# Convolution pieces moved, identity turned at two places, and attention heads packed in two tiles instead of three

## The chip, the cores and the metric

The kernel runs on one core of one Trainium2 chip. The metric is the device time of one launch in microseconds, the median of the runs. The engines are TensorE (PE, the matrix engine; its weight loads are listed as PEld), VectorE (DVE), ScalarE (ACT), GpSimd (POOL) and SyncE (SP, which only issues transfers here).

## The reference

The input is 32 images of 128 tokens and 192 features. Five layers follow one another, and the last four are added to what goes into them:

- a depthwise convolution with 7 taps along the tokens, a product with a 192 x 192 matrix, a layer norm and a relu;
- an attention of 12 heads in which queries and keys are the normalised input scaled per head, causal, whose values are the input less an average embedding, with an output matrix of 2304 x 192;
- a feed-forward layer 192, 768, 192 with exact GELU, and for the first six rows of each tensor a small mixture of experts instead;
- an attention of 12 heads of 16 features with weights and biases per head, no mask, and an output matrix with a bias;
- a second feed-forward layer.

The change touches the first, the second and the fourth. The fourth is, for one image:

```
xh = layernorm(h).reshape(n, 12, 16)
q, k, v = split(einsum('nhd,hde->nhe', xh, W_qkv) + b_qkv)
p = softmax(q k^T / sqrt(192))
h = h + (p v).reshape(n, 192) @ W_out + b_out
```

## The kernel before

The program is four phases that run one after the other: `mixing_phase` (convolution and the first attention), `feed_forward_phase` 0, `attention_phase` (the second attention) and `feed_forward_phase` 1. Every engine has its own hand-written list of work, and semaphores connect them; each engine takes its list strictly in order. Only the activations `h` for all 32 images stay in SBUF throughout.

**Mixing phase.** Images are convolved in runs: run 0 is images 0 and 1, run 1 is images 2 and 3, and from then on a run is four images. A run is a first tap on ScalarE (L575, `tap0`) and twelve pieces on VectorE (L329, `convolve(run, lo, hi)` does the pieces from lo to hi; pieces alternate between the two halves of the features, L339). When all twelve are done, TensorE may make the pointwise product of the run's images (L644, `pointwise`, waits at L645). Ahead of the loop over images there is a hand-written opening. VectorE's is L480 to L529: it finishes run 0 and two pieces of run 1, then goes through the layer norms of images 0 and 1 (`ln1_a`, `ln1_b`, `ln2_a`, `ln2_b`), squares the head weights (L501 to L504), scales the keys (L385, `scale_0`), computes the low parts of the output matrix (L511, L513), and takes the row maxima of image 0 in three blocks (L388, `row_max`) with pieces of run 1 between them. `inverse_sum` (L397) follows, for which GpSimd waits to normalise the probabilities (L288). GpSimd also computes the reciprocal roots of the norms (L274, L278) and the products of the second half of the features (L282). In the layer norms VectorE has to wait for other engines several times: for the pointwise product of image 1 before `ln1_a(1, 1)` (L353), and for ScalarE's relu before `ln2_a(1, 1)` (L368). TensorE's opening is L770 to L779: pointwise products of images 0 and 1, the transposes of image 0 (L666), its scores (L677), the transposes of image 1, the value products of image 0 (L713 to L717, after VectorE's L513), and the pointwise product of image 2.

**Attention phase.** It is a software pipeline over steps t from -5 to 34. In step t TensorE does in this order (L1690 to L1710): the scores of image t+1 (L1598), the transposed scores of image t (L1613), the weighted sum of image t-1 (L1624), the transposes of image t+3 (L1638), the projection to queries of image t+2 (L1648), the turning back of the weighted sum of t-1 (L1657), the transposes of the row maxima of t+1 (L1667), the transposes of the normalised heads of t-2 (L1676, `transpose_on`) and the output product of t-3 (L1686, `project_out`). ScalarE copies k and q (L1535, L1539), the weighted sum (L1543) and the turned heads (L1547) out of PSUM and does the exponentials (L1552). VectorE takes row maxima (L1478), normalises the heads (L1499, L1501) and adds the result to h (L1483); it starts on the first image only when GpSimd has cleared its tiles (L1453 to L1458, the wait is L1517).

The 12 heads lie in three groups of four. In a group a head has 32 columns, of which 17 are used: 16 features and a column of ones that carries the sum of the softmax and the biases. Ahead of the pipeline TensorE folds the weights: Wq with Wk, and Wv with Wo, three products each (L1579). A product in float32 takes two passes in the matrix engine, a transpose one. So the transposes of the heads are three passes of 128 columns for an image and the output product is three products or six passes of 192 columns.

The three places of the attention phase that need to be followed together:

```
for g in range(GR):
    ins = nc.tensor.transpose(groups(OT)[:, g],
                              on[k % 2][:, ROWS * g:ROWS * g + ROWS].rearrange("l p d -> l (p d)"), ident[:])
...
for g in range(GR):
    ins = nc.tensor.matmul(bank[:, Y, 0:D], ot[k % 2][:, g, :], mvo[:, g, :], start=(g == 0),
                           stop=(g == GR - 1))
```

## Time and profile before

| | |
|---|---|
| median of 3 runs | 1021.95 us (1020.88 to 1022.25) |
| the profiled execution's own time | 1022.78 us |
| its span, first to last instruction | 1021.0 us |
| busy: TensorE, its weight loads, VectorE | 953.1 us (93%), 842.9 us (83%), 741.7 us (73%) |
| busy: ScalarE, GpSimd | 592.5 us (58%), 358.2 us (35%) |
| mean granted clock of TensorE | 0.978 of full |

All busy times and stretches are those of the one profiled execution, and times within it count from its span's start. Matmuls overlap in the matrix engine, so the time of a group of matmuls is read from start to start, not as the sum of their durations.
### The profile page before, as it was taken

Reading aid. Unit: us, or ns where it says so; the run is one execution under the profiler, and the core shown is the slowest. Engines: PE = TensorE matmul, PEld = TensorE weight load, DVE = VectorE, ACT = ScalarE, POOL = GpSimd, SP = SyncE. Lnnn points to the kernel's source line nnn. Section 1 sums busy time; section 2 is a strip of 40 time slices with the busy share of each in tenths; the row PEclk is TensorE's granted clock in tenths of the full one; section 3 lists DMA queues with packets and bytes.
Section 4 is the critical chain, followed back from the end, with each engine's and each line's share of the span. In section 5 each row is a group of like instructions: output and inputs, shape, how many; then the busy total and the mean of one; then the engine's idle time right before and its main releaser. Section 6 shows DMA issues by size and latency. Waiting matters only on the chain. (4 is left out here: it accounts for less than half of the span.)

```text
span 1021.0 us, 24009 instructions
## 1 busy us (share of the span) xinstructions
PE 953.1 (93%) x9262; PEld 842.9 (83%) x9262; DVE 741.7 (73%) x2231; ACT 592.5 (58%) x1825; POOL 358.2 (35%) x281
## 2 busy tenths in 40 slices
PE   1889999999999999999978999986999999699998
PEld 1678888888888888888858999985888888599997
DVE  6888788888888867865537765745777776478884
ACT  2575776676576564665535464443656665366563
POOL 2256677756754444544413221202011220011110
PEclk9899999999999999999998999997999999999999
DMA  7657778897750000000019000002000000000000
GB/s 186 147 138 140 159 145 156 170 178 146 150 112 1 1 1 1 2 1 2 1 8 259 1 2 1 1 5 57 3 3 3 3 3 2 2 15 26 25 31 31
DMA packets 24875, 59.18 MB, mean 58 GB/s; under 512 B 3398, under 2 KB 16315, under 8 KB 24508
## 3 DMA queue, kind: packets, MB, share of 16 engines
q0 software_dynamic: 7056, 38.54, 19.1%
q1 hardware_dynamic: 17708, 19.12, 7.7%
q8 instruction: 74, 1.21, 0.5%
q14 instruction: 37, 0.30, 0.1%
HBM read 54.21 MB, written 3.15 MB: 56 GB/s over the span
## 5 line engine op out<-in xcount | busy, mean ns | idle before, releaser
L564 ACT ACTIVATE probs<-s_ps,nmax 128x128 f32<-128x128 f32 x384 | 141.2, 435 | 2.4 <-DVE nmax L393 2.3
L558 ACT ACTIVATE probs_t<-ring 128x512 f32<-128x512 f32 x96 | 50.4, 598 | 130.5 <-PE ring L703 130.5
L1166 ACT ACTIVATE gf_f<-hid_ps_f,b 128x256 f32<-128x256 f32 x192 | 79.5, 465 | 80.0 <-PE hid_ps_f L1245 78.7
L274 POOL TENSOR_TENSOR rstd<-mv,nhalf 128x1 f32<-128x1 f32 x32 | 59.8, 1870 | 162.7 <-DVE mv L355 162.7
L393 DVE CUSTOM_DVE_ANT_0 s_ps<-s_ps,mask 128x128 f32<-128x128 f32 x384 | 99.1, 322 | 22.3 <-PE s_ps L677 21.1
L288 POOL TENSOR_TENSOR probs<-probs,rinv 128x1536 f32<-128x1536 f32 x32 | 93.5, 2921 | 46.9 <-DVE rinv L401 46.9
L960 POOL TENSOR_TENSOR rstd_f<-mv_f,nhalf 128x2 f32<-128x2 f32 x32 | 31.7, 990 | 219.0 <-DVE mv_f L1003 219.0
L564 ACT ACTIVATION_READ_ACCUMULATOR probs<-s_ps,nmax 128x1 f32 x384 | 106.1, 276 | 0.0
L339 DVE SCALAR_TENSOR_TENSOR conv<-x_pad,taps,conv 96x512 f32<-96x512 f32 (+1 forms) x108 | 104.4, 987 | 1.8 <-ACT conv L579 1.8
L572 ACT ACTIVATE g<-ring 128x512 f32<-128x512 f32 (+1 forms) x160 | 93.1, 609 | 0.8 <-PE ring L717 0.8
L1552 ACT ACTIVATE probs_t_a<-bank_a 128x384 f32<-128x384 f32 x128 | 55.6, 490 | 62.4 <-PE bank_a L1613 62.4
L1021 DVE TENSOR_TENSOR gl_f<-gf_f,gh_f 128x512 fp32r<-128x512 f32 x96 | 66.2, 696 | 34.1 <-ACT gh_f L1171 33.0
L677 PE MATMUL s_ps<-ys,xt 128*64 128x256 f32 (+1 forms) x768 | 73.7, 344 | 4.4 <-DVE ys L385 4.2
L1478 DVE TENSOR_REDUCE nmax_a<-bank_a 128x3 f32<-128x384 f32 x128 | 62.5, 552 | 19.8 <-PE bank_a L1598 19.8
L1256 PE MATMUL out_ps_f<-w,gh_f 128*128 128x384 f32 x384 | 72.8, 338 | 3.0 <-DVE h L1030 3.0
L677 PEld LDWEIGHTS s_ps<-ys,xt 128*64 128x64 f32 x768 | 54.9, 145 | 21.3 <-issue 7.8
L726 PE MATMUL o_ps<-g,probs_t 128*64 128x192 f32 x768 | 69.5, 330 | 0.0
L722 PE MATMUL o_ps<-g,probs_t 128*128 128x192 f32 x384 | 67.7, 326 | 1.0 <-ACT probs_t L558 1.0
L1256 PEld LDWEIGHTS out_ps_f<-w,gh_f 128*128 128x128 f32 x384 | 65.5, 188 | 3.4 <-issue 3.4
L282 POOL TENSOR_TENSOR ys_half<-xt,wqk 128x1024 f32<-128x1024 f32 x32 | 60.5, 1890 | 13.3 <-ACT xt L550 13.3
L1449 POOL TENSOR_TENSOR rstd_a<-mv_a,nhalf 128x1 f32<-128x1 f32 x32 | 17.6, 549 | 135.3 <-DVE mv_a L1490 135.3
L713 PE MATMUL ring<-w,xs_hi 128*128 128x512 f32 (+1 forms) x160 | 62.5, 391 | 2.5 <-ACT g L572 2.0
(195 smaller groups left out, 2643.9 us busy)
## 6 DMA issues: line engine op xcount, KB each, us to landing
wte_acc<-in_wte POOLq DMA_DIRECT2D x49, 768.0 KB, 9.8
cls_a<-in_a SPq DMA_DIRECT2D x10, 576.0 KB, 11.2
out<-h SPq DMA_DIRECT2D x16, 192.0 KB, 2.0
x_pad<-in_x SPq DMA_DIRECT2D x2, 1152.0 KB, 19.1
g<-in_w_o SPq DMA_DIRECT2D x1, 1152.0 KB, 6.3
g<-in_w_o SPq DMA_DIRECT2D x2, 576.0 KB, 9.8
raw<-in_ffn_w SPq DMA_DIRECT2D x2, 576.0 KB, 7.3
x_pad<-in_x SPq DMA_DIRECT2D x4, 192.0 KB, 6.9
```

The costliest lines, as they stand in the source:

```text
L288: nc.gpsimd.tensor_tensor(probs[:, q], probs[:, q], rinv[:, q, :, None].to_broadcast([L, H, L]), ALU.mult).then_inc(probs_ready, 1)
L339: nc.vector.scalar_tensor_tensor(dst, x_pad[:, c, first:last, t:t + L], taps[:, c, t:t + 1], dst, ALU.mult, ALU.add).then_inc(conv_step, 1)
L393: ins = nc.vector.tensor_tensor_reduce(head, head, mask[:, i // 2, :], 1.0, 3e38, ALU.add, ALU.min, nmax[:, q, HG * j + i:HG * j + i + 1])
L564: ins = nc.scalar.activation(probs[:, q, i, :], s_ps[:, j, L * (i % HG):L * (i % HG) + L], ACT.Exp, bias=nmax[:, q, i:i + 1], scale=-1.0, ...
L572: nc.scalar.activation(g[q][:, lo:hi], ring[G_BANK[j]][:, 0:hi - lo], ACT.Copy).then_inc(bank_free[G_BANK[j]], 1)
L677: return nc.tensor.matmul(dst[:, lo:lo + 2, 0:keys], x[:, queries], y[:, lo:lo + 2, 0:keys], start=start, stop=not start, skip_group_check ...
L713: nc.tensor.matmul(dst, xs_hi[q][:, 0, :], w3[:, HI, lo:hi], start=True, stop=False)
L722: nc.tensor.matmul(o_ps[:, 0:D], probs_t[:, j, :], g[q][:, D * j:D * j + D], start=(j == 0), stop=False, skip_group_check=True)
L726: ins = nc.tensor.matmul(o_ps[rows, 0:D], probs_t[:, j, queries], g[q][:, D * j:D * j + D], start=False, stop=(j == H - 1), skip_group_che ...
L1021: nc.vector.tensor_tensor(gl[q][:, c], gf[:, c], f32(gh[q][:, c]), ALU.subtract).then_inc(g_lo, 1)
L1166: ins = nc.scalar.activation(gf[:, c, :], hid_ps[i][:, T2 * (c % 2):T2 * (c % 2) + T2], ACT.Gelu, bias=b1[:, c:c + 1])
L1256: nc.tensor.matmul(out_ps[:, i, 0:2 * D], gh[q][:, c, t], w2[:, c].rearrange("f s d -> f (s d)"), start=(c == 0), stop=False, skip_group_c ...
```

## The change

In the mixing phase, pieces 3 and 4 of run 1 go between `ln1_b(0, 0)` and `ln1_a(1, 1)`, piece 5 stays where piece 3 stood, pieces 6 and 7 go ahead of `ln2_a(1, 1)`, and pieces 8 to 11 all stand between the second and third block of row maxima. TensorE turns the identity 22 times, into a bank that is not in use, between the transposes and the scores of image 0. In the attention phase it does so 24 times behind the folded weights and six times at the head of the steps t = -2 and t = -1. The heads are stored 17 columns apart instead of 32, so the 204 columns take two tiles, of 128 and 76: two transposes and two output products an image. The folded matrix Wv Wo is arranged alike; folding it takes six products that accumulate three by three instead of three single ones, and ScalarE copies it in two pieces. The spare columns of the normalised heads are gone, and with them GpSimd's clearing of the two tiles `on`.

```
@@ -491,9 +491,10 @@
             ln1_b(0, 0)
+            convolve(1, 3, 5)
             ln1_a(1, 1)
             ln2_a(0, 0)
-            convolve(1, 3, 4)
+            convolve(1, 5, 6)
             ln2_b(0, 0)
@@ -502,6 +503,7 @@
             nc.vector.tensor_scalar(nneg[:], nreg[:, 0:1], -1.0, None, ALU.mult).then_inc(nneg_ready, 1)
+            convolve(1, 6, 8)
             ln2_a(1, 1)
@@ -514,13 +516,11 @@
             row_max(0, 0, 0)
-            convolve(1, 4, 6)
             row_max(0, 0, 1)
-            convolve(1, 6, 8)
+            convolve(1, 8, TAP_STEPS)
             row_max(0, 0, 2)
...
             scale_0(1, 1)
-            convolve(1, 8, TAP_STEPS)
             inverse_sum(0, 0)
@@ -772,6 +772,8 @@
             transpose_xn(0, 0, False)
+            for _ in range(22):
+                nc.tensor.transpose(ring[0][:, 0:L], ident[:], ident[:])
             scores(0, 0)
@@ -798,6 +800,7 @@
 HROWS = GF + 1
+PACK = (128, H * (HD + 1) - 128)
@@ -1384,10 +1387,10 @@
         rinv = sb("rinv", [L, H])
-        on = [sb(f"on{q}", [L, H, 32]) for q in range(2)]
-        ot = [sb(f"ot{q}", [128, GR, L]) for q in range(2)]
+        on = [sb(f"on{q}", [L, H, HD + 1]) for q in range(2)]
+        ot = [sb(f"ot{q}", [128, 2, L]) for q in range(2)]
         aqk = sb("aqk", [128, GR, 128])
-        mvo = sb("mvo", [128, GR, D])
+        mvo = sb("mvo", [128, 2, D])
@@ -1453,8 +1456,6 @@
                 nc.gpsimd.memset(xp[i][:, :, :, ONE], 1.0).then_inc(set_up, 1)
-            for q in range(2):
-                nc.gpsimd.memset(on[q][:], 0.0).then_inc(set_up, 1)
             nc.gpsimd.memset(nmax[:], 0.0).then_inc(set_up, 1)
@@ -1498,7 +1499,7 @@
                 dve.wait_ge(rinv_ready, k + 1)
-                nc.vector.tensor_tensor(on[k % 2][:, :, 0:ONE + 1], heads[:, :, 0:ONE + 1],
+                nc.vector.tensor_tensor(on[k % 2][:], heads[:, :, 0:ONE + 1],
                                         rinv[:, :, None].to_broadcast([L, H, ONE + 1]), ALU.mult).then_inc(on_ready, 1)
@@ -1514,7 +1515,7 @@
                 if t == FIRST:
-                    dve.wait_ge(set_up, 2 * XBUF + 3)
+                    dve.wait_ge(set_up, 2 * XBUF + 1)
                 if 0 <= t + 4 < B:
@@ -1544,7 +1545,8 @@
                 act.wait_ge(ot_in_bank, k + 1)
-                nc.scalar.activation(ot[k % 2][:], groups(OT), ACT.Copy).then_inc(ot_ready, 1)
+                nc.scalar.activation(ot[k % 2][:].rearrange("m t l -> m (t l)"), bank[:, OT, 0:2 * L],
+                                     ACT.Copy).then_inc(ot_ready, 1)
@@ -1554,7 +1556,8 @@
             act.wait_ge(mvo_in_bank, 1)
-            nc.scalar.activation(mvo[:], bank[:, ROWS:ROWS + GR, 0:D], ACT.Copy).then_inc(mvo_ready, 1)
+            nc.scalar.activation(mvo[:, 0, :], bank[:, ROWS, 0:D], ACT.Copy).then_inc(mvo_ready, 1)
+            nc.scalar.activation(mvo[0:PACK[1], 1, :], bank[0:PACK[1], ROWS + 1, 0:D], ACT.Copy).then_inc(mvo_ready, 1)
             for t in range(FIRST, LAST):
@@ -1581,9 +1584,10 @@
                 ins.then_inc(aqk_in_bank, 1)
-                for g in range(GR):
-                    ins = nc.tensor.matmul(bank[:, ROWS + g, 0:D], att["wv"][:, g, :], att["wo"][:, g, :], start=True,
-                                           stop=True)
+                for t, n in enumerate(PACK):
+                    for g in range(GR):
+                        ins = nc.tensor.matmul(bank[0:n, ROWS + t, 0:D], att["wv"][:, g, 128 * t:128 * t + n],
+                                               att["wo"][:, g, :], start=(g == 0), stop=(g == GR - 1))
                 ins.then_inc(mvo_in_bank, 1)
@@ -1628,7 +1632,7 @@
                     pe.wait_ge(aqk_ready, 1)
-                    pe.wait_ge(mvo_ready, 1)
+                    pe.wait_ge(mvo_ready, 2)
                 pe.wait_ge(xp_ready, k + 1)
@@ -1672,9 +1676,9 @@
                 pe.wait_ge(exp_ready, ROWS * (weighted - 1) + 2)
-                for g in range(GR):
-                    ins = nc.tensor.transpose(groups(OT)[:, g],
-                                              on[k % 2][:, ROWS * g:ROWS * g + ROWS].rearrange("l p d -> l (p d)"), ident[:])
+                packed = on[k % 2][:].rearrange("l h d -> l (h d)")
+                for t, n in enumerate(PACK):
+                    ins = nc.tensor.transpose(bank[0:n, OT, L * t:L * t + L], packed[:, 128 * t:128 * t + n], ident[:])
                 ins.then_inc(ot_in_bank, 1)
@@ -1682,13 +1686,20 @@
                 pe.wait_ge(exp_ready, ROWS * (weighted - 1) + 3)
-                for g in range(GR):
-                    ins = nc.tensor.matmul(bank[:, Y, 0:D], ot[k % 2][:, g, :], mvo[:, g, :], start=(g == 0),
-                                           stop=(g == GR - 1))
+                for t, n in enumerate(PACK):
+                    ins = nc.tensor.matmul(bank[:, Y, 0:D], ot[k % 2][0:n, t, :], mvo[0:n, t, :], start=(t == 0),
+                                           stop=(t == 1))
                 ins.then_inc(y_in_bank, 1)
+            def keep_warm(n):
+                for _ in range(n):
+                    nc.tensor.transpose(bank[:, 2 * ROWS - 1, 0:L], ident[:], ident[:])
+
             fold_weights()
+            keep_warm(24)
             for t in range(FIRST, LAST):
+                if -3 < t < 0:
+                    keep_warm(6)
                 scored, weighted = min(max(t + 2, 0), B), min(max(t + 1, 0), B)
@@ -1735,7 +1746,7 @@
             "wk": sb("wk_a", [HROWS, GR, 128]),
-            "wv": sb("wv_a", [HROWS, GR, 128]),
+            "wv": sb("wv_a", [HROWS, GR, sum(PACK)]),
             "wo": sb("wo_a", [HROWS, GR, D]),
@@ -1767,15 +1778,22 @@
-    def spread(w, one):
+    def packed(w):
+
+        out = np.zeros((ROWS, HD, GR, H, HD + 1), np.float32)
+        for i in range(H):
+            out[i % ROWS, :, i // ROWS, i, :] = w[i].T
+        last = np.zeros((1, GR, H * (HD + 1)), np.float32)
+        last[0, 0, ONE] = 1.0
+        return np.concatenate([out.reshape(GF, GR, H * (HD + 1)), last])
+
+    def spread(w):
...
             out[p, :, :, p, 0:HD + 1] = w[:, p].transpose(2, 0, 1)
-        last = np.zeros((1, GR, 128), np.float32)
-        last[0, 0, ONE] = one
-        return np.concatenate([out.reshape(GF, GR, 128), last])
+        return np.concatenate([out.reshape(GF, GR, 128), np.zeros((1, GR, 128), np.float32)])
@@ -1804,9 +1822,9 @@
         "gw": get("L0_ffn_G_W").transpose(1, 0, 2).reshape(D, 2 * NCLS),
-        "att_wq": spread(qkv[:, :, 0], 0.0),
-        "att_wk": spread(qkv[:, :, 1], 0.0),
-        "att_wv": spread(qkv[:, :, 2], 1.0),
+        "att_wq": spread(qkv[:, :, 0]),
+        "att_wk": spread(qkv[:, :, 1]),
+        "att_wv": packed(qkv[:, :, 2]),
         "att_wo": w_out,
```

## Rows read from the trace of the kernel before

**Rows 1.** The page's slices: busy tenths of TensorE and its granted clock, 40 slices.
```profile
PE   1889999999999999999978999986999999699998
...
PEclk9899999999999999999998999997999999999999
```
**Rows 2.** Stretches: length, busy PE, PEld, DVE, ACT, POOL, clock, DMA share, GB/s.
```profile
36.10:40.28 4.18, 0.86 (x5) 0.65 (x5) 4.18 (x15) 4.18 (x19) 0.00 (x0) 1.00 0.69 170
...
64.50:68.86 4.36, 1.53 (x13) 1.29 (x13) 4.36 (x13) 2.80 (x11) 3.45 (x4) 1.00 0.48 59
...
691.26:695.10 3.84, 0.00 (x0) 0.02 (x1) 1.22 (x5) 0.65 (x1) 2.25 (x8) 0.63 0.07 14
695.10:705.90 10.80, 8.22 (x60) 6.91 (x64) 5.84 (x20) 3.25 (x6) 2.20 (x4) 0.50 0.54 128
...
719.34:869.83 150.49, 150.18 (x2589) 134.36 (x2589) 112.86 (x313) 93.74 (x218) 19.35 (x27) 1.00 0.01 3
```
**Rows 3.** Timeline of one attention step: start, us, engine, line, operation, tiles, count.
```profile
800.29 0.83 PE L1648 MATMUL bank_a<-kt_a,aqk_a 128*128 128x128 f32 x6
...
801.53 0.53 ACT L1539 ACTIVATE qt_a<-bank_a 128x384 f32<-128x384 f32 x1
801.61 0.49 PE L1676 MATMUL bank_a<-ident,on_a 128*128 128x128 f32 x3
...
801.94 1.14 PE L1686 MATMUL bank_a<-mvo_a,ot_a 128*128 128x192 f32 x6
...
803.01 0.95 PE L1598 MATMUL bank_a<-kt_a,qt_a 32*128 32x128 f32 x24
```
**Rows 4.** Group of L1686 by form: busy, mean ns, idle before.
```profile
L1686 PE MATMUL bank_a<-mvo_a,ot_a 128*128 128x192 f32 x192 | 36.7, 327 | 0.7 <-issue 0.7
```
**Rows 5.** Timeline, score blocks while the pipeline fills, with their waits.
```profile
714.51 0.95 PE L1598 MATMUL bank_a<-kt_a,qt_a 32*128 32x128 f32 x24 [0.50 <-DVE on_a L1501]
...
719.34 0.95 PE L1598 MATMUL bank_a<-kt_a,qt_a 32*128 32x128 f32 x24 [0.17 <-DVE on_a L1501]
```
**Rows 6.** Timeline of the start of the attention phase.
```profile
690.12 1.14 PE L1585 MATMUL bank_a<-wo_a,wv_a 65*128 65x192 f32 x6
...
691.93 0.78 POOL L1457 MEMSET on_a<- 128x384 f32 x2
...
693.10 0.36 DVE L1486 BATCH_NORM_STATS2 stats_a<-h 128x6 f32<-128x192 f32 x1 [4.05 <-POOL nmax_a L1458]
...
695.11 0.88 PE L1638 MATMUL bank_a<-ident,xp_a 128*128 128x128 f32 x3 [3.85 <-DVE xp_a L1509]
...
697.48 1.49 PE L1648 MATMUL bank_a<-kt_a,aqk_a 128*128 128x128 f32 x6
...
699.55 1.66 PE L1598 MATMUL bank_a<-kt_a,qt_a 32*128 32x128 f32 x24 [0.58 <-ACT qt_a L1539]
...
705.13 1.28 PE L1598 MATMUL bank_a<-kt_a,qt_a 32*128 32x128 f32 x24
```
**Rows 7.** Timeline of the opening of the mixing phase.
```profile
16.38 0.37 DVE L353 BATCH_NORM_STATS2 stats<-y_ps 128x6 f32<-128x192 f32 x1 [1.80 <-PE y_ps L654]
...
21.68 0.36 DVE L368 BATCH_NORM_STATS2 stats<-h 128x6 f32<-128x192 f32 x1 [1.18 <-ACT h L540]
...
24.88 4.11 PE L677 MATMUL s_ps<-ys,xt 128*64 128x256 f32 x24 [4.17 <-DVE ys L385]
...
31.84 1.90 POOL L282 TENSOR_TENSOR ys_half<-xt,wqk 128x1024 f32<-128x1024 f32 x1 [6.66 <-ACT xt L550]
...
32.03 2.39 DVE L339 SCALAR_TENSOR_TENSOR conv<-x_pad,taps,conv 96x256 f32<-96x256 f32 x2
...
39.05 1.66 DVE L339 SCALAR_TENSOR_TENSOR conv<-x_pad,taps,conv 96x256 f32<-96x256 f32 x4
...
41.12 2.75 POOL L288 TENSOR_TENSOR probs<-probs,rinv 128x1536 f32<-128x1536 f32 x1 [7.39 <-DVE rinv L401]
...
42.33 4.11 PE L677 MATMUL s_ps<-ys,xt 128*64 128x256 f32 x24
...
68.86 0.59 PE L653 MATMUL y_ps<-pw,conv 97*128 97x192 f32 x2 [1.96 <-DVE conv L339]
```

## The prediction

> **What bounds the kernel now.** I read the page's slices first: the matrix engine is busy at nine tenths or more almost everywhere and its granted clock is full except at the seams between stages [rows 1]. So time can be won in two ways: fewer passes where the matrix engine is saturated, or shorter seams. The stretches say where each holds [rows 2]. From 719.34 to 869.83 us, which is 27 attention steps from the start of one score block to that of another, the engine is busy 150.18 of 150.49 us at full clock: a step takes 5.57 us and is nothing but its passes. Before it, from 691.26 to 695.10, the engine has no work at all and the clock falls; from 695.10 to 705.90 it works 8.22 of 10.80 us at 0.50, the 1.2 GHz level. In the mixing stage's opening, 36.10 to 40.28 us, it does 0.86 us of work and the clock falls at the end of that.
>
> **Attention, per image.** The three identity turns of L1676 start at 801.61 and the next group at 801.94: 0.33 us, so 0.11 each. The six passes of L1686 start at 801.94, the scores at 803.01; inside the group the spacing is (1.14 - 0.327)/5 = 0.163 us [rows 3], with 0.327 the length of one pass [rows 4]. Packing leaves two turns and four passes, so a step loses 0.11 + 2 x 0.163 = 0.435 us; by the whole distance of 1.07 over six it would be 0.47. Both tiles still move 128 and 192 columns, so I give no credit for the 76 narrow rows. The copy of two tiles instead of three on ScalarE and the denser store of VectorE lie beside the passes and count nothing.
>
> Does the next step's score block follow? It waits for q, whose copy ends at 801.53 + 0.53 = 802.06, and would start at 802.58: 0.5 us of slack is left [rows 3]. Where the step was limited by the other chain (scores, score copies, k and q copies, scores again), it took 719.34 - 714.51 = 4.83 us, with waits of 0.50 and 0.17 us at its ends [rows 5]. The new step of 5.14 us stays above that floor. The late thing next would be this chain, 0.3 us away. Images whose step already sits on it gain nothing. So 27 steps, and three more at the end that hold a turn group and an output group, give 30 x 0.435 = 13.05 us; the last two output groups (each behind the addition of the one before it) give 2 x 0.33 more: **13.7 us**, bounds 13.0 and 14.8.
>
> **Attention, start.** Folding Wv and Wo now takes twelve passes instead of six: 6 x 0.163 = 1.0 us, and then 24 turns of identity at 0.11, 2.6 us. From 690.12 [rows 6] that is 690.12 + 12 x 0.163 + 2.6 = 694.7. Both lie in the wait that ended at 695.11. The two copies of the folded matrix on ScalarE, one more than before, end long before that too. GpSimd clears two tiles less: 0.78 us for the pair at 691.93, ahead of the clear for which VectorE waited until 693.10 [rows 6], so the first normalised image comes about 0.7 us earlier, at 694.4; the turns make the engine 0.3 us late for it, and this is taken back at the second image, which VectorE delivers 0.7 us earlier and which the engine then meets idle. The first group of six turns (0.65 us) lies before that second image and is hidden; the second stands between projecting q and the scores, beside the q copy of 0.53 us [rows 3], and costs 0.1 us.
>
> What this buys is the clock. On the chain to 705.13 stand a second group of transposes (0.88 cold, 0.49 full), q projected twice (1.49 against 0.83) and a score block (1.66 against 0.95) [rows 3, 6]: 0.4 + 2 x 0.66 + 0.7 = 2.4 us. With the 0.7 us of the clears and the 0.1 us lost: **3.0 us**. Bounds: 3.8 (half of the 8.22 us at low clock is 4.1, less what lies beside other waits, [rows 2]) and, if the clock falls in the wait just before the fold, 1.0.
>
> **Mixing, start.** Twelve convolution pieces of images 2 and 3 exist either way. Two go into VectorE's wait of 1.80 us that ends at 16.38, two into the one of 1.18 us that ends at 21.68; a piece is 1.66/4 = 0.42 us [rows 7], so both pairs fit, the second with 0.3 us to spare. Its cover gone, it would delay the chain by those 0.83 us. After 31 us VectorE used to run eight pieces between row maxima: two of them took 2.39 us, beside GpSimd's 1.90 us product that started at 31.84, the others 0.42 each: 4.9 us. Four are left, behind two blocks of row maxima instead of one, at about 33.0: 1.7 us, or 2.4 if the last 0.7 us of GpSimd's product still blocks them. So the chain that goes on through the reciprocal at VectorE to GpSimd's product at 41.12 [rows 7] moves by 2.5 to 3.2 us. ScalarE's third block of exponentials ends close to it and may take some; I take **2.8 us**, bounds 1.5 and 3.5. Nothing later gives it back: the last wait of the matrix engine is at 68.86, for VectorE's convolution [rows 7], which hangs on the same chain, and behind it the slices read full [rows 1].
>
> Here a row meets a rule. The 2.39 us say that a VectorE operation waits when a GpSimd product is under way. By the Trainium skill, SBUF — State Buffer, section SBUF: two separate sides, the one that starts first holds the shared ports for its whole instruction, for VectorE only with two SBUF inputs. If the earlier scores make GpSimd's product start inside VectorE's long subtraction, by that rule GpSimd waits and the four pieces pay nothing, 3.2 us instead of 2.5; the sum takes the middle anyway.
>
> The 22 turns before the first scores start at 20.7 us. At half clock a turn takes 0.22 and they cost 22 x 0.22 = 4.8 us and end at 25.5, against 24.88 when the scores started before, but the clock should rise on the way; the scores then run at full clock. This by itself is worth nothing: VectorE reaches the first row maximum only after its subtractions, at 31.0. The pointwise product that followed the wait to 40.3 now finds its images ready, and the score block of 42.33, 4.11 us at low clock, runs full or is hidden.
>
> **Sum.** 13.7 + 3.0 + 2.8 = 19.5 us. The profiled execution took 1022.78 us (span 1021.0); the median is 0.8 us below. 1022.78 - 19.5 - 0.8 gives 1002.5 us.
>
> **Rivals.** *Turning identity does not hold the clock.* For: no row has only turns for long. Against: from 64.50 to 68.86 us the engine did nothing but twelve turns and the clock stayed 1.00, where from 36.10 to 40.28 us five products left it falling [rows 2]. If it were so, 24 turns at 0.22, twice the 0.11, last 5.3 us from 692.1, and the first transposes start at 697.4 instead of 695.11, with two groups of 1.3 us behind: the start loses 3 us instead of winning 3. Mixing keeps 2 us. 13.7 - 3 + 2 = 12.7: **1009.3 us**. The Trainium skill has this as a rule, in TensorE: Matmul & The Clock Gate, Part 4: PE-mode transpose: a transpose does not count as a busy engine for the clock. By that rule, this case.
>
> *The attention step does not shorten.* The chain through ScalarE's copies replaces the passes. For: the floor is 0.3 us below. Against: q's copy has 0.5 us of slack [rows 3, 5]. Only 3.0 + 2.8 and the tail's 1 us stay: **1015 us**.
>
> *Slower.* The shorter steps leave the matrix engine waits in which the clock falls. One fall cost up to 4.1 us (half of the 8.22 us between 695.10 and 705.90 [rows 2]), so from the fifth fall in the attention stage on, the 19.5 us are gone; with a fall in every third step, nine times, 37 us: **1039 us**. Against: in the steps on the floor, 714 to 719 us, with waits of half a microsecond, the clock was not touched [rows 1, 5].
>
> **How the numbers follow.** Forecast 0.80, no hold by turns 0.12, no shorter step 0.06, slower 0.02. The forecast's own range is 1000 to 1006.5 (all bounds at once 999.9 and 1006.5). The range asked for reaches on to the first rival: 999.5 to 1009.5. A difference of 0.2%, 2 us, is what can be told from none; faster by that 0.97, within it 0.01, slower 0.02.
>
> **What would show it.** The attention stretch: score blocks 5.14 us apart with the engine still busy throughout; waits of more than 0.1 us before them would prove me wrong. The granted clock at 1.00 from the fold to the first scores, which start near 698, and the second scores 3 us earlier against the fold. In the mixing opening: VectorE's waits before 16.4 and 21.7 filled, no low clock near 41 us, and the GpSimd product of 41.12 at 38 to 38.6. The forecast fails if identity turns run at 0.22 us throughout, or if the first gain is gone by 70 us.

## The result, and the profile after

The changed kernel takes **1003.79 us** (median of 4 runs, 1003.08 to 1005.51) against 1021.41 (4 runs) before: a ratio of 0.9829, interval 0.9812 to 0.9846. The forecast was 1002.5, its own range 1000 to 1006.5. The profiled execution took 1003.87 us, its span 1002.1. But two terms of the sum missed, and a gain that was in no term made up for them. The spans show it, cut at the start of the same products in both traces (us; "low clock" is the time within the span at which the record of the clock stands at the 1.2 GHz level):

| stretch | before | after | change | predicted |
|---|---|---|---|---|
| start to last product of mixing | 528.8 | 527.0 | -1.8 | -2.8 |
| to first hidden product of the class tokens (feed-forward 0) | 48.0 | 45.5 | -2.5 | 0 |
| to the weight fold of attention | 112.6 | 113.1 | +0.5 | 0 |
| to the second score block | 15.8 | 14.1 | -1.7 | -3.0 |
| to the last output product of attention | 181.2 | 167.3 | -14.0 | -13.7 |
| to the last product of feed-forward 1 | 130.6 | 131.1 | +0.5 | 0 |
| low clock, whole span | 45.5 | 30.7 | | |

(Rounded; the six changes add up to the 18.9 us of the span.) The page's slices, TensorE's busy tenths and its granted clock, against [rows 1]:

```profile
PE   3889999999999999999996899998999999699997
...
PEclk9999999999999999999998999999999999899999
```

The clock is better at the seams, not yet full. **The attention step**, from the timeline of one image, against [rows 3]:

```profile
795.88 0.95 PE L1602 MATMUL bank_a<-kt_a,qt_a 32*128 32x128 f32 x24
...
799.98 0.52 ACT L1540 ACTIVATE qt_a<-bank_a 128x384 f32<-128x384 f32 x1
...
800.06 0.38 PE L1681 MATMUL bank_a<-ident,on_a 128*128 128x128 f32 x2
...
800.28 0.82 PE L1690 MATMUL bank_a<-mvo_a,ot_a 128*128 128x192 f32 x4
...
801.02 0.95 PE L1602 MATMUL bank_a<-kt_a,qt_a 32*128 32x128 f32 x24
```

Two score blocks are 801.02 - 795.88 = 5.14 us apart, as forecast. The turns go from 0.33 to 800.28 - 800.06 = 0.22, the output product from 1.07 to 0.74. The q copy ends at 800.50, 0.52 before the scores: the slack kept its size. The group of score products between 719 and 850 us shows no idle time before it; the step is passes and nothing else:

```profile
L1602 PE MATMUL bank_a<-kt_a,qt_a 32*128 32x128 f32 x624 | 24.7, 287 | 0.0
```

**The mixing opening**, timeline, against [rows 7]:

```profile
16.24 0.37 DVE L353 BATCH_NORM_STATS2 stats<-y_ps 128x6 f32<-128x192 f32 x1 [1.02 <-PE y_ps L654]
...
20.36 4.90 PE L776 MATMUL ring<-ident 128*128 128x128 f32 x22
...
21.54 0.36 DVE L368 BATCH_NORM_STATS2 stats<-h 128x6 f32<-128x192 f32 x1 [0.40 <-ACT h L540]
...
28.28 2.56 DVE L515 TENSOR_TENSOR w<-g,w 64x2304 fp32r<-64x2304 f32 x1 [0.31 <-ACT w L626]
...
30.04 2.56 POOL L282 TENSOR_TENSOR ys_half<-xt,wqk 128x1024 f32<-128x1024 f32 x1 [4.99 <-ACT xt L550]
...
32.88 1.67 DVE L339 SCALAR_TENSOR_TENSOR conv<-x_pad,taps,conv 96x256 f32<-96x256 f32 x4
...
65.70 0.59 PE L653 MATMUL y_ps<-pw,conv 97*128 97x192 f32 x2 [1.95 <-DVE conv L339]
```

Both waits of VectorE shrank by about the 0.8 us of two pieces (1.80 to 1.02, 1.18 to 0.40). The product that stood at 68.86 comes at 65.70, 3.2 us earlier. The low stretch of before, 6.8 us from 40.3 on, is gone, as expected. But windows show two new ones (columns as in [rows 2]; the clock is third from the end):

```profile
46.30:49.70 3.40, 3.40 (x8) 2.67 (x9) 3.40 (x15) 1.89 (x10) 0.00 (x0) 0.52 1.00 410
...
66.80:70.20 3.40, 3.40 (x10) 2.68 (x9) 3.29 (x13) 2.01 (x8) 1.41 (x1) 0.52 1.01 202
```

Both follow a wait of TensorE of about 2 us, and the engine is busy all the time while it is slow. Only the second costs time: the first lies ahead of 65.70, where the engine waits for VectorE in any case. From that product to the first product of the averages (y_ps<-share,wte_sum) it is 298.1 us here and 296.5 in the trace of before. Of 3.2 us gained by 66 us, 1.8 is left at the stage's end. **The attention start**, timeline, against [rows 6]:

```profile
685.63 0.91 PE L1584 MATMUL bank_a<-wk_a,wq_a 65*128 65x128 f32 x6 [1.58 <-PEq L825]
...
686.37 2.33 PE L1589 MATMUL bank_a<-wo_a,wv_a 65*128 65x192 f32 x12
...
688.50 4.28 PE L1696 MATMUL bank_a<-ident 128*128 128x128 f32 x24
...
692.61 0.49 PE L1642 MATMUL bank_a<-ident,xp_a 128*128 128x128 f32 x3
...
695.55 0.95 PE L1602 MATMUL bank_a<-kt_a,qt_a 32*128 32x128 f32 x24
...
699.69 0.95 PE L1602 MATMUL bank_a<-kt_a,qt_a 32*128 32x128 f32 x24 [0.25 <-ACT qt_a L1540]
```

The fold came out of a wait of 1.58 us, and the clock fell at 688.1, as the fold ended, and rose at 691.5. The 24 turns took 4.28 us instead of 2.6: at half clock first and at full clock at the end, and what stands behind them in this stage ran at full clock.

### The profile page after: what moved, and what is told of

The parts are those of the page before. It is cut to its first block and busy times, and to the rows that moved or that the text cites. A ratio compares the mean times of both kernels' runs of the same rounds, so it can differ in the third digit from the quotient of the medians.

```text
span 1002.1 us, 23944 instructions
## 1 busy us (share of the span) xinstructions
PE 943.7 (94%) x9230; PEld 834.4 (83%) x9230; DVE 739.2 (74%) x2231; ACT 589.1 (59%) x1826; POOL 358.6 (36%) x279
## 5 line engine op out<-in xcount | busy, mean ns | idle before, releaser
L339 DVE SCALAR_TENSOR_TENSOR conv<-x_pad,taps,conv 96x512 f32<-96x512 f32 (+1 forms) x108 | 102.2, 967 | 1.7 <-ACT conv L579 1.7
L677 PE MATMUL s_ps<-ys,xt 128*64 128x256 f32 (+1 forms) x768 | 69.4, 330 | 0.2 <-issue 0.2
L677 PEld LDWEIGHTS s_ps<-ys,xt 128*64 128x64 f32 x768 | 51.8, 139 | 15.8 <-issue 1.2
L1244 PE MATMUL hid_ps_f<-xs_hi_f,w 128*128 128x256 f32 x192 | 57.7, 300 | 6.0 <-DVE xs_lo_f L1019 6.0
```

The lines of the kernel that those rows point to most:

```text
L339: nc.vector.scalar_tensor_tensor(dst, x_pad[:, c, first:last, t:t + L], taps[:, c, t:t + 1], dst, ALU.mult, ALU.add).then_inc(conv_step, 1)
L677: return nc.tensor.matmul(dst[:, lo:lo + 2, 0:keys], x[:, queries], y[:, lo:lo + 2, 0:keys], start=start, stop=not start, skip_group_check ...
L1244: nc.tensor.matmul(dst, w1[:, W1_HI, cols], xs_hi[q][:, 0, :], start=True, stop=False)
```

## The experiments

Each kernel was compared with the kernel before in up to 5 interleaved rounds. The first four ran on one chip beside 11 runs of it (median 1022.27), the next four on another beside 9 (1022.50), the last four on a third beside 11 (1021.76). The ratio is not the quotient of the two medians, and the two can differ by 1 us: for *conv_alone*, below, the medians say 3.2 us and the ratio 4.3.

**One part at a time.** *pack_alone* has the packing and no turn, and keeps the old order of the convolution.

```
-            for _ in range(22):
-                nc.tensor.transpose(ring[0][:, 0:L], ident[:], ident[:])
...
-            keep_warm(24)
             for t in range(FIRST, LAST):
-                if -3 < t < 0:
-                    keep_warm(6)
```

> Packing of the heads alone, on the kernel before. My theory: it carries the change. The attention stretch gives 14.0 us as in the trace of after, and the two clears that GpSimd no longer makes give 0.7 us at the start of the phase: 1021.4 - 14.7 = 1006.7 us. The score blocks stand 5.14 us apart. Rival: convolution and turns are worth nothing and packing brings the whole 17.6 us, 1003.8 us.

Measured 1007.73 us (1006.14 to 1009.24), ratio 0.9851 (0.9837 to 0.9865). Fold to second scores 15.0 us instead of 15.8 (the two clears less), from there to the last output 167.9 instead of 181.2: 13.4 us, not 14.0. *turns_alone*, below, takes 0.4 off that stretch without any packing.

*conv_alone* is the kernel before with the twelve convolution pieces in the new order.

```
+            convolve(1, 3, 5)
...
-            convolve(1, 3, 4)
+            convolve(1, 5, 6)
...
+            convolve(1, 6, 8)
...
-            convolve(1, 4, 6)
-            convolve(1, 6, 8)
+            convolve(1, 8, TAP_STEPS)
...
-            convolve(1, 8, TAP_STEPS)
```

> The moved convolution pieces alone. My theory: GpSimd's product of 41.1 us comes 2.5 to 3.2 us earlier and the fall of the clock near 40 us is gone; later falls may take up to 1.6 us of it, as at 66.8 us in the trace of after. 1.5 to 3.2 us faster, 1018.2 to 1019.9 us. Rival: the gain is given back by a fall of the clock near 46 and 67 us, same time within 0.5 us as before.

Measured 1019.08 us (1016.83 to 1021.54), ratio 0.9958 (0.9945 to 0.9971). GpSimd's product of 41.12 comes at 38.02, 3.1 earlier, and 1.6 is left at the end of mixing.

*turns_alone* is the kernel before with the 22 turns in mixing and the 24, 6 and 6 in attention.

> The identity turns alone, at both places. My theory: nothing in the mixing phase, where VectorE's subtractions end at 31 us whatever the scores do; in the attention phase the second score block comes 1 to 2.4 us earlier. The clears are still made, so no 0.7 us. 1 to 2.4 us faster, 1019 to 1020.4 us. Rival (the turns do not count for the clock): the attention start is 3 us later, 1024 us, and no rise of the clock while only turns run.

Measured 1017.64 us (1015.93 to 1020.28), ratio 0.9959 (0.9946 to 0.9972), more than expected. In its profile mixing ends 1.1 us earlier, the attention start is 2.4 us shorter (13.3), and the first feed-forward stage is 2.6 us shorter, though nothing was changed there.

*no_turns* is the kernel after the change without any turn.

> The change without its identity turns at either place. My theory: about 1.7 us slower than the change, 1005.5 us, the loss all before the second score block of the attention phase. Rival (turns are worth nothing because the clock falls at other places instead): 1003.8 us like the change.

Measured 1006.57 us (1003.66 to 1007.93), ratio 0.9842 (0.9827 to 0.9857). The parts alone took 14.5, 3.2 and 4.6 us off, 22.4 together; the whole took 17.6. They don't add. Stage by stage in the profiles, the parts come to 2.8 us more than the whole: 0.9 in the mixing stage, 1.4 at the attention start and 1.0 in feed-forward 1, less 0.5 elsewhere. Nor did the loss of *no_turns* lie where the theory had it. One stage differs where no code does: feed-forward 0 takes 45.4 and 45.5 us in the profiles of *turns_alone* and *after*, 47.9 to 48.2 in the four others.

**Whose are the 2.5 us of feed-forward 0?** *no_turn_mix* leaves out the 22 turns of mixing alone.

> The kernel after the change without the 22 identity turns ahead of the first scores; the 36 turns of the attention stage stay. Theory: these turns make the scores run at full clock and so let GpSimd's product of image 1 start inside VectorE's long subtraction; without them GpSimd's product blocks the four convolution pieces and its normalising product of image 0 starts at 39.2 us of the span instead of 38.0: about 1.0 us slower than the kernel after the change, 1004.8 us. Rival: the turns are worth nothing by themselves, 1003.8 us. Second question: the feed-forward stage after mixing was 2.5 us shorter in the kernels with turns. If the mixing turns are behind that, the stretch from the last mixing product to the first class-hidden product goes from 45.5 back to 48.0 us and the time is 1007.3 us; if it is where the clock's fall happens to land, it can be either.

Measured 1005.83 us (1002.5 to 1007.03), ratio 0.9833 (0.9818 to 0.9849). The theory missed in its profile: GpSimd's normalising product starts at 38.05, not 39.2. The stage took 48.4 us. But *warm_fold*, below, has these 22 turns and is the same program up to that stage's end, and there it took 47.7. So I ran the changed kernel itself once more.

> The kernel after the change itself, once more, to see how much of its profile is its own and how much the moment at which the clock's fall lands. Theory: the 2.5 us that the first feed-forward stage won in one profile are no part of the change, for a kernel equal up to that stage's end had the two low stretches of 10.2 and 3.4 us: the runs spread over some 3 us or more, 1003 to 1007 us, median about 1004.5 us, and the stretch from the last mixing product to the first class-hidden product is either about 45.5 or about 48 us. Rival: it is the change's own; every run is within 1 us of 1003.8 and the profile shows 45.5 us again.

Measured 1006.83 us (1004.99 to 1007.07), ratio 0.9844 (0.9829 to 0.9858). The stretch is 48.2 us. Windows of the same places, first the kernel after the change, then the same kernel again:

```profile
531.90:539.70 7.80, 6.25 (x34) 5.84 (x35) 4.54 (x13) 3.74 (x7) 2.70 (x3) 0.61 0.89 181
556.00:562.00 6.00, 3.51 (x33) 3.34 (x31) 5.74 (x14) 1.18 (x3) 2.04 (x2) 1.00 0.48 98
562.00:566.00 4.00, 4.00 (x31) 4.00 (x30) 3.09 (x10) 3.83 (x10) 0.38 (x1) 1.00 0.00 0
```

```profile
532.20:541.00 8.80, 7.11 (x32) 6.71 (x33) 4.61 (x14) 4.48 (x9) 2.75 (x4) 0.51 0.92 185
556.00:562.00 6.00, 3.51 (x26) 3.33 (x25) 5.79 (x15) 1.67 (x4) 2.03 (x2) 0.94 0.59 123
562.00:566.00 4.00, 4.00 (x25) 4.00 (x24) 2.38 (x5) 0.84 (x2) 0.00 (x0) 0.66 0.00 0
```

One program, the same waits, two outcomes: a low stretch of 6.8 us at the seam in the one; 10.2 us there and 3.4 more behind the class tokens' transposes in the other. The eleven traces whose waits at this seam are the same fall into two groups: three with 45.4 or 45.5 us, eight with 47.7 to 48.4. The short outcome stands beside the long one on each of two chips, so it is not the chip either. The 2.5 us belong to no part of the change. The same holds for a low stretch of 3.4 us at 367 us, just behind the averages: the way from these to the end of mixing takes 163.2 to 163.4 us in the nine traces that have it (that of before among them) and 161.7 in the five that don't.

**What the turns in attention are worth.** *no_turn_att* is the changed kernel without the 36 turns of that stage.

> The kernel after the change without the 24, 6 and 6 identity turns of the attention stage; the 22 of the mixing opening stay. Theory: they are what cut the low clock at the attention start from 13.7 to 3.4 us; without them the stretch from the fold to the second score block goes from 14.1 back to about 15.2 us (the two cleared tiles less keep 0.5 us), so 1 us slower than the kernel after the change: 1004.8 us. Rival: the clock is the same without them, because it is the real work that raises it: 14.1 us and no change.

Measured 1004.82 us (1003.27 to 1006.03), ratio 0.9828 (0.9813 to 0.9843). Fold to second scores 15.0 us, 1.0 more than with the turns, as the theory had it, with 13.7 us of low clock instead of 3.4. Its median is 2.0 us below that of the changed kernel on the same chip and 1.0 above that of its first runs: the medians can't tell 1 us here, the stretch can.

Part of this 1.0 us is given back at the next seam. In the three packed kernels without these turns (*pack_alone*, *no_turns*, *no_turn_att*) the clock is low for 6.8 us behind attention, and feed-forward 1 takes 130.4 or 130.5 us. In the five that have them and no turns at that seam (*after*, *after_again*, *no_turn_mix*, *warm_mix*, *warm_fold*) it is low for 10.2 us, and the stage takes 131.0 to 131.2. Which of the two it is follows the kernel here, not the execution. From the fold to the last product of feed-forward 1 it is 313.0 to 313.3 us without the turns and 312.3 to 312.5 with them in the four of the five that start the fold alike: the turns are worth 0.6 to 1.0 us in all.

This trace also tells which fall costs the mixing stage its time. Up to the end of mixing its program is that of the changed kernel. It has the low stretch near 47 us but by chance not the one at 67, and goes from 65.70 to the averages in 296.5 us, as the kernel before did:

```profile
66.80:70.20 3.40, 3.40 (x17) 2.72 (x16) 3.29 (x13) 2.81 (x12) 1.41 (x1) 1.00 1.00 201
```

**Filling the waits that were left.** *warm_mix* puts 14 turns into each of the two later waits of the mixing opening.

```
+                if k == 2:
+                    pe.wait_ge(ypre_ready, 4)
+                    for _ in range(14):
+                        nc.tensor.transpose(y_ps[:, 0:L], ident[:], ident[:])
                 if ahead2:
                     pointwise(k + 2, q)
+                if k == 1:
+                    for _ in range(14):
+                        nc.tensor.transpose(o_ps[:, 0:L], ident[:], ident[:])
```

> The kernel after the change with 14 more identity turns in each of the two later waits of the matrix engine in the mixing opening: ahead of the transposes of image 2 (engine idle from 43.3 to 45.2 us of the span) and ahead of the pointwise product of image 4 (idle from 63.6 to 65.7). Theory: the low clock at 46 to 50 us and at 67 to 70 us, which gave back 1.4 us of the opening's gain, comes from these waits; with 1.5 us of turns in each the clock stays full, the mixing stage ends 1.4 us earlier (525.6 instead of 527.0) and the time is 1002.4 us. Rival: turns hold no clock, or the falls come from other waits: the two low stretches stay, no change, 1003.8 us, or 0.5 us slower where a turn delays a product.

Measured 1002.34 us (1000.71 to 1004.89), ratio 0.9813 (0.9798 to 0.9827). Timeline of the first of the two places, and the windows of both low stretches:

```profile
43.30 1.69 PE L742 MATMUL o_ps<-ident 128*128 128x128 f32 x14
45.37 0.44 PE L666 MATMUL o_ps<-ident,xn 128*128 128x128 f32 x2 [0.37 <-ACT xn L545]
```

```profile
47.00:50.40 3.40, 3.16 (x14) 2.22 (x12) 3.40 (x20) 2.12 (x11) 0.00 (x0) 1.00 1.03 423
...
66.80:70.20 3.40, 3.40 (x17) 2.76 (x16) 3.29 (x13) 2.68 (x12) 1.27 (x1) 1.00 1.09 223
```

Both are at full clock. The averages start at 362.4 instead of 363.8: 1.4 us, as expected. (The end of mixing, 524.1, holds 1.5 more, the stretch at 367 us that fell out in this execution, and feed-forward 0 had its short outcome.) One such trace could be chance, as *no_turn_att* shows. But of the eight traces that have the new order of the convolution and no turns in these waits, seven have a fall between 66 and 69 us, and of the three that have the turns (this one, *warm_mix_seams* and *warm_more*) none. That the median met the forecast of 1002.4 is in part luck: the forecast starts from 1003.8, and the same kernel's second median is 1006.83.

*warm_fold* puts 12 turns ahead of the weight fold.

```
+            keep_warm(12)
             fold_weights()
             keep_warm(24)
```

> The kernel after the change with 12 more identity turns ahead of the weight fold of the attention stage, where the matrix engine is idle from 684.05 to 685.63 us. Theory: the clock fell at 688.2 us because of that wait, and the fall cost the attention start 1.3 us of the 3.0 that were predicted; with the wait filled there is no fall, and the stretch from the fold to the second score block goes from 14.1 to 12.8 us: 1002.5 us in all. Rival: the wait is the engine's sequencer getting into the new stage, so the turns stand behind it, the fold comes 1.3 us later, and the clock falls all the same: 1003.8 to 1005 us.

Measured 1004.17 us (1002.68 to 1004.28), ratio 0.982 (0.9806 to 0.9833). Timeline:

```profile
686.41 1.50 PE L1696 MATMUL bank_a<-ident 128*128 128x128 f32 x12 [1.57 <-PEq L825]
687.75 0.83 PE L1584 MATMUL bank_a<-wk_a,wq_a 65*128 65x128 f32 x6
...
690.37 2.79 PE L1696 MATMUL bank_a<-ident 128*128 128x128 f32 x24
```

The theory and the rival held one half each. No fall: 24 turns take 2.79 us, and fold to second scores 12.3. But the turns stand behind the sequencer's wait, and the fold is 1.4 us later.

*warm_seams* puts turns at the beginning of both feed-forward stages.

```
+            for _ in range(28):
+                nc.tensor.transpose(hid_ps[0][:, 0:L], ident[:], ident[:])
             transpose_x(0, 0)
+            for _ in range(12):
+                nc.tensor.transpose(hid_ps[0][:, 0:L], ident[:], ident[:])
             hidden(0, 0)
```

> The kernel after the change with identity turns at the beginning of both feed-forward stages: 28 ahead of their first transposes (the matrix engine idle from 527.3 to 531.95 us, and from 867.3 to 871.5) and 12 between these and the first hidden product (1.5 us idle). Theory: turns count for the clock. The low clock of 6.8 us after the mixing stage and of 10.2 us after attention goes, in which the engine had about 3.4 and 4 us of work at twice its length after the waits: the stretch from the last mixing product to the first class-hidden product goes from 45.5 to about 43 us, the last feed-forward stage from 131.0 to about 127.5 us, 6 us in all: 998 us. Rival: transposes do not count as a busy engine; the low stretches stay, the turns at half clock last 6.2 us instead of 3.1 and delay each stage by up to 3 us: 1004 to 1010 us.

Measured 999.52 us (998.29 to 1004.01), ratio 0.9777 (0.9764 to 0.979). Timeline at the seam behind attention:

```profile
870.79 3.25 PE L1352 MATMUL hid_ps_f<-ident 128*128 128x128 f32 x28 [0.72 <-PEq L1368]
874.30 0.66 PE L1234 MATMUL x_ps_f<-ident,xf_f 128*128 128x128 f32 x4 [0.26 <-ACT xf_f L1161]
874.79 1.47 PE L1355 MATMUL hid_ps_f<-ident 128*128 128x128 f32 x12
876.50 0.38 PE L1244 MATMUL hid_ps_f<-xs_hi_f,w 128*128 128x256 f32 x1 [0.23 <-DVE xs_lo_f L1019]
876.72 0.28 PE L1245 MATMUL hid_ps_f<-xs_hi_f,w 128*128 128x256 f32 x1
```

In some 5.7 us the engine did almost nothing but turns and four transposes, and the products behind them take 0.28 us where they took 0.41 in the changed kernel:

```profile
874.50 0.41 PE L1245 MATMUL hid_ps_f<-xs_hi_f,w 128*128 128x256 f32 x1
```

The last stage is 128.4 us instead of 131.1. In the three traces with these turns none of the six seams has a fall; in the eleven without them all 22 have one.

This profile, of the slowest of the five runs (1004.01 us), shows losses too. The clock fell at the class tokens' transposes, where it had not in *after*, for 6.8 us: feed-forward 0 takes 46.2 us, not 43. And the fall at the weight fold lasted twice as long, through the fold and most of the 24 turns:

```profile
687.48 4.05 PE L1593 MATMUL bank_a<-wo_a,wv_a 65*128 65x192 f32 x12
691.32 4.19 PE L1700 MATMUL bank_a<-ident 128*128 128x128 f32 x24
```

Fold to second scores is 15.7 us in this execution: with its turns no better than the kernel before without any.

*warm_mix_seams* joins the two.

> The kernel after the change with the turns of the two former kernels together: 14 and 14 in the later waits of the mixing opening, and 28 and 12 at the beginning of each feed-forward stage. Theory: the gains lie in different stretches and add, 1.45 and 4.3 us below 1003.8: 998.0 us, the mean granted clock at 0.993 or above. Rival: the clock's falls only move to the next wait (after the feed-forward turns there was a new one of 6.8 us at the class tokens' transposes): 999.5 us.

Measured 997.91 us (996.36 to 999.58), ratio 0.9769 (0.9753 to 0.9785), 8.9 us below *after_again* on the same chip. The low clock within the span is 7.4 us, in two stretches of 3.4 and the last half microsecond.

*warm_more* adds 16 turns ahead of the class tokens' transposes, and 12 behind the last product of the first feed-forward stage.

```
             def transpose_classes():
+                for _ in range(16):
+                    nc.tensor.transpose(cls_ps[:, 0:L], ident[:], ident[:])
...
                 step(u, u % 2, u + 2 < NPAIR, u + 1 < NPAIR)
+            if first:
+                for _ in range(12):
+                    nc.tensor.transpose(hid_ps[0][:, 0:L], ident[:], ident[:])
```

> As the kernel before it, with 16 more turns ahead of the class tokens' transposes in the first feed-forward stage (the matrix engine idle for 2.5 us there) and 12 at the very end of that stage, behind its last product instead of ahead of the weight fold. Theory: the first takes away the low stretch of 6.8 us at 558 us where it falls (up to 3 us, in the runs that have it, so about 1.5 in the median); the second runs while the engine's sequencer gets into the attention stage, so that the clock does not fall at 688 us and the attention start wins 1.3 us without the 1.4 us that turns behind the sequencer's wait cost: 995 to 996 us. Rival: the sequencer starts into the new stage only when the turns are done, and the class transposes come later by the turns: no better than the kernel before it, 998 us.

Measured **995.17 us** (994.85 to 997.98), ratio 0.9745 (0.973 to 0.9761), the fastest of all: 26.6 us under the kernel before on that chip and 11.7 under *after_again*. Timeline across the seam, and the page's clock:

```profile
677.92 1.48 PE L1272 MATMUL out_ps_f<-w,gl_f 128*128 128x192 f32 x12
679.24 1.48 PE L1375 MATMUL hid_ps_f<-ident 128*128 128x128 f32 x12
681.01 0.91 PE L1600 MATMUL bank_a<-wk_a,wq_a 65*128 65x128 f32 x6 [0.30 <-PEq L832]
...
693.64 0.95 PE L1618 MATMUL bank_a<-kt_a,qt_a 32*128 32x128 f32 x24 [0.25 <-ACT qt_a L1556]
```

```profile
PEclk9999999999999999999999999999999999999999
```

The sequencer's wait shrank from 1.58 to 0.30 us: the way into the new stage went on beside the turns, and the fold is no later (113.1 us behind the first hidden product of the class tokens, as before it). Fold to second scores: 693.64 - 681.01 = 12.6 us. Feed-forward 0 takes 43.7 us. Against *warm_mix_seams* the 16 turns are worth 1.5 us and the 12 are worth 1.4, read from the two stretches. Low clock within the span: 5.4 us of the 45.5 before.

## Why the prediction was right, and where it missed

**Attention, per image: right.** 0.43 us off a step where 0.435 was worked out, and 14.0 in all against 13.7. *pack_alone* shows 13.4 without any turn.

**Attention, start: 1.7 of 3.0 us.** The mechanism was right. The step that failed is the one that took the engine from the fold into the turns at full clock. The condition stood among the bounds ("if the clock falls in the wait just before the fold, 1.0"), and it was met, at 688.1. *warm_more* closes that wait, and the start wins 15.8 - 12.6 = 3.1 us (15.76 and 12.63). The stretch without the turns was 15.0: 0.7 of the 1.7 are the clears, as forecast, and 1.0 the turns. How deep the fall goes is not fixed. Seven traces have the wait of 1.58 us, the fold and the 24 turns in this order: one has no fall there (*turns_alone*, 13.3 us with the clears still made), five have 3.4 us of low clock (14.1 us) and one has 6.8 (*warm_seams*, 15.7). With 12 more turns ahead of the fold (*warm_fold*, *warm_more*) neither trace has a fall.

**Mixing, start: 1.8 of 2.8 us.** The step to GpSimd's product was right (37.96, forecast 38 to 38.6). The step that failed is "Nothing later gives it back": of two falls that had not been there, the one behind the wait of 1.95 us at 65.70 costs 1.6 us (298.1 against 296.5 to the averages). The same wait, 1.96 us at 68.86, stood in the kernel before and met no fall. *warm_mix* fills it, and the 296.5 are back.

**The turns before the first scores "by itself worth nothing": wrong by up to 1 us.** The score products behind them ran faster, as forecast: 2.52 us for the 24 of L677 instead of 4.11. In the old order they bring GpSimd's product from 41.1 to 40.1 (*turns_alone*). In the new one it depends on when the clock rises in that execution: without them it is 38.02 in *conv_alone* and 38.05 in *no_turn_mix*, no later than with them (37.96), and 39.22 in *no_turns*, where the score products stay slow for longer. Timelines of the last two, the long product of GpSimd and the four pieces behind it:

```profile
31.30 1.90 POOL L282 TENSOR_TENSOR ys_half<-xt,wqk 128x1024 f32<-128x1024 f32 x1 [6.13 <-ACT xt L550]
...
33.00 1.67 DVE L339 SCALAR_TENSOR_TENSOR conv<-x_pad,taps,conv 96x256 f32<-96x256 f32 x4
```

```profile
32.47 1.90 POOL L282 TENSOR_TENSOR ys_half<-xt,wqk 128x1024 f32<-128x1024 f32 x1 [7.02 <-ACT xt L550]
...
33.29 2.55 DVE L339 SCALAR_TENSOR_TENSOR conv<-x_pad,taps,conv 96x256 f32<-96x256 f32 x4
```

In *no_turns* GpSimd's product ends at 34.37 and the pieces, from 33.29, take 0.9 us more. With turns (*after*) it starts at 30.04, inside VectorE's subtraction of 28.28 to 30.84, and takes 2.56 instead of 1.90; in *after_again* 2.91 from 29.96, in *turns_alone* 3.35 from 29.39. The earlier it starts, the longer it gets: it ends at 32.6 to 32.9 each time. In the new order VectorE, whose pieces start at 32.9 or later, pays nothing then. By the Trainium skill, SBUF — State Buffer, section SBUF: two separate sides, of a GpSimd operation and a VectorE operation with two SBUF inputs (or in a 2-port mode), the one that starts first keeps the shared ports to the end of its instruction. The runs agree in both directions: 2.56 to 3.35 us instead of 1.90 for GpSimd, 2.55 instead of 1.67 for VectorE.

**Rival "turning identity does not hold the clock": fell.** In *after* the clock rose within the 24 turns; in *warm_seams* it was held through 5.7 us of almost nothing else. But the row that the prediction gave against it did not bear it out: the twelve turns and the wait between 64.50 and 68.86 us stand in *after* too, from 62.21 to 65.70, and there the clock fell. The Trainium skill, TensorE: Matmul & The Clock Gate, Part 4: PE-mode transpose, says that a transpose does not count as a busy engine in the same way; for these fp32 turns the runs say that it holds and raises the clock. The rivals "the step does not shorten" and "slower" fell with the step of 5.14 us at full clock.

**What was in no term:** 2.5 us in the first feed-forward stage, which the same kernel did not have when it ran again (1006.83 us there, ratio 0.9844, outside the forecast's own range). The nine runs of it have their median at 1005.2. So the first median flatters the change by 1 to 2 us, that it lay 1.3 us from the forecast was luck, and 1002.5 was 2.7 too low: 1.0 and 1.3 us are the two terms that missed, the rest lies in the small losses. Feed-forward 1 gave 0.5 back, with 10.2 us of low clock at its seam instead of 6.8, which is the change's own, as said above. The 0.5 us between the class tokens and the fold stand in every packed kernel whose fold is not delayed (113.1) and in no other (112.6), without low clock. They build up evenly through the stage, at products that wait for nothing the profile shows; their cause stays open. Not tried: the changed kernel with the old order of the convolution.

## What to carry to other kernels

Cost a seam by its clock as well as by its wait, and list the waits of the matrix engine behind the change (those met by a fall here were of 1.58, 1.93, 1.95, 2.49 and 4.22 us): after a shift, a wait that was harmless may be followed by a fall. Cheap identity products fill such waits. Where the wait is the sequencer's way into the next stage, they belong behind the last work of the stage before: at the head of the next one they queue behind that wait (*warm_fold*). When two kernels differ by 2 or 3 us, compare them stretch by stretch, and run one of them again before a gain is credited to an edit.

## What the runs showed that I had not expected

- One and the same program had 30.7 us of low clock in one profile and 37.5 in the other, and 3 us more time. The spread between two executions is as large as a whole part of this change (conv_alone, 3.2 us).
- The sequencer's way into a new stage (1.58 us) overlaps with work already queued: 0.30 us are left with 12 turns there.
- The 22 turns at 20.4 us take 0.22 us each (22 in 4.90 us), half clock, though the record of the clock reads 1.00 there.
- Turns at one seam changed how long the clock stays low at a later one: in the packed kernels 10.2 us behind attention with turns at the attention start, 6.8 without, at the same waits.
